# LoRA B matmuls placed between the tiles of a gate or up unit

**Profiler page.** The page is one execution under the profiler, slowest core; times in us unless marked ns, Lnnn a source line. Parts: engine busy times, 40 slices in busy tenths (PEclk is TensorE's granted clock), DMA queues, the critical chain, the costliest instruction groups (busy, mean ns, idle before and its releaser), DMA issues.

```text
span 1875.2 us, 28589 instructions
## 1 busy us (share of the span) xinstructions
PE 1848.1 (99%) x8352; PEld 1528.0 (81%) x8352; DVE 1458.3 (78%) x2871; ACT 604.7 (32%) x761; POOL 143.4 (8%) x269
## 2 busy tenths in 40 slices
PE   6999999999999999999999999999999999999998
PEld 5888888778888888778888888778888888787886
DVE  4888886886888885886888886886888886885653
ACT  4333333224333333224333333224333333222330
POOL 4000000010000000010000000000000000001010
PEclk8999999999999999999999999999999999999999
DMA  7555543444555544444555444444444444445652
GB/s 227 185 156 167 159 131 127 159 152 125 184 164 168 152 140 129 146 158 145 168 167 163 144 130 148 142 154 147 140 147 139 131 135 148 144 137 178 196 181 82
DMA packets 157060, 285.60 MB, mean 152 GB/s; under 512 B 16930, under 2 KB 97970, under 8 KB 156514
## 3 DMA queue, kind: packets, MB, share of 16 engines
q1 hardware_dynamic: 143906, 248.56, 41.7%
q0 software_dynamic: 13120, 36.71, 6.8%
HBM read 264.17 MB, written 44.11 MB: 164 GB/s over the span
## 4 chain that ended last, share of the span: by engine, by line
PE 96%; SPq 1%; issue 1%; DMA 1%; DVE 1%; ACT 0%; DVEq 0%; POOL 0%; ACTq 0%; POOLq 0%
PE out_ps L928 12%; PE out_ps L930 11%; PE out_ps L929 11%; PE gate_ps L928 9%; PE gate_ps L930 9%; PE up_ps L928 8%; PE gate_ps L929 8%; PE up_ps L930 8%; PE up_ps L929 8%; PE gate_ps L952 2%; PE t_ps L928 2%; PE up_ps L952 2%; PE t_ps L929 2%; PE t_ps L930 2%; PE t_ps L962 1%; PE out_ps L952 1%
## 5 line engine op out<-in xcount | busy, mean ns | idle before, releaser
L490 ACT ACTIVATE w_hi<-w_raw 128x1024 fp32r<-128x1024 f32 x320 | 336.8, 1053 | 496.1 <-PE gate_ps L952 216.5
L647 DVE TENSOR_TENSOR w_lo<-w_raw,w_hi 128x1024 fp32r<-128x1024 f32 x320 | 390.7, 1222 | 116.0 <-ACT w_hi L490 108.4
L744 DVE COPY_PREDICATED room<-q_mask,code_ps 128x256 f32<-128x256 uint8 (+1 forms) x840 | 361.8, 479 | 2.9
L928 PE MATMUL gate_ps<-x_hi,w_hi 128*128 128x512 f32 x704 | 282.1, 401 | 8.9 <-DVE x_lo L653 8.9
L928 PE MATMUL out_ps<-act_hi,w_hi 128*128 128x512 f32 x704 | 280.7, 399 | 0.0
L930 PE MATMUL gate_ps<-x_hi,w_lo 128*128 128x512 f32 x704 | 276.7, 393 | 0.0
L929 PE MATMUL gate_ps<-x_lo,w_hi 128*128 128x512 f32 x704 | 275.2, 391 | 0.0
L930 PE MATMUL out_ps<-act_hi,w_lo 128*128 128x512 f32 x704 | 274.6, 390 | 0.0
L929 PE MATMUL out_ps<-act_lo,w_hi 128*128 128x512 f32 x704 | 274.1, 389 | 0.0
L738 DVE TENSOR_SCALAR q_mask<-room,thr 128x256 uint8<-128x256 f32 (+1 forms) x840 | 272.0, 364 | 0.7
L928 PE MATMUL up_ps<-x_hi,w_hi 128*128 128x512 f32 x672 | 268.3, 399 | 0.0
(11 more groups left out here) (118 smaller groups left out, 2113.4 us busy)
## 6 DMA issues: line engine op xcount, KB each, us to landing
w_raw<-w_in SPq DMA_DIRECT2D x268, 512.0 KB, 3.5
b_raw<-bgu_gathered SPq DMA_DIRECT2D x264, 128.0 KB, 2.5
w_raw<-weff_scratch SPq DMA_DIRECT2D x32, 512.0 KB, 4.3
bgu_gathered<-bgu_in SPq DMA_DIRECT2D x32, 352.0 KB
x_scratch<-x POOLq DMA_DIRECT2D x32, 256.0 KB, 2.4
out<-x POOLq DMA_DIRECT2D x32, 256.0 KB, 2.7
ad_gathered<-ad_in SPq DMA_DIRECT2D x32, 192.0 KB
w_raw<-ad_gathered SPq DMA_DIRECT2D x12, 512.0 KB, 3.2
```

Source lines behind the costliest of these rows:

```text
L490: return nc.scalar.activation(dst, src, ACT.Copy)
L647: nc.vector.tensor_tensor(w_lo[:, c % SLOTS, :], w_raw[:, c % 2, :], f32(w_hi[:, c % SLOTS, :]), ALU.subtract).then_inc(w_split, 1)
L744: add(lambda: nc.vector.copy_predicated(target, q_mask[:, 2 * (i % 3) + chain, 0:width], code_of.to_broadcast([P, width])), after=0, befor ...
L928: mm(out_ap, w_hi_ap, m_hi, start=start, stop=False)
```

**Old kernel.**

| what | value |
|---|---|
| time, median of 3 runs | 1876.96 us (1876.0 to 1877.15) |
| span of the profiled execution | 1875.2 us |
| PE busy | 1848.1 us (99%) |
| DVE busy | 1458.3 us (78%) |
| ACT busy | 604.7 us (32%) |
| share of PE in the chain that ended last | 96% |
| 128-column matmuls of L952 into gate_ps and up_ps | 368 + 336 |

**Task.**

```python
def lora_add(base, inp, A, B):                 # A, B picked per sequence, rank 16
    t = einsum('bri,bni->bnr', A[idx], inp)
    return base + einsum('bor,bnr->bno', B[idx], t) * 0.5
gate = lora_add(x @ W_gate.T, x, A_gate, B_gate)        # 1024 -> 2752
up   = lora_add(x @ W_up.T,   x, A_up,   B_up)
act  = silu(gate) * up
x = x + lora_add(act @ W_down.T, act, A_down, B_down)   # 2752 -> 1024
x = x + x @ w_eff.T                                     # w_eff from the codebook
```

**Modification.** In `pair` and `pair_up`, the four LoRA matmuls of a unit no longer follow its last tile. One stands behind each of tiles 3, 4, 5 and 6 (counted from 0), so ahead of tiles 4 to 7, and the unit's last matmul is that of tile 7. The wait for `b_split` moves with the first of them. The number of matmuls is the same. The first pair of a group, its last unit and the down units keep their row.

```diff
-            def unit(slot, out_ap, moving, start=True, stop=False, tiles=KT, wait=None, mark=None):
+            def unit(slot, out_ap, moving, start=True, stop=False, tiles=KT, wait=None, mark=None, between=None):
...
+                    if between and k < tiles - 1:
+                        between(k)
...
+            def lora_between(out_tile, b_ap, t_ap, n_b):
+                def between(k):
+                    pair = k - (KT - 1 - NPAIR)
+                    if pair == 0:
+                        pe.wait_ge(b_split, n_b)
+                    if pair >= 0:
+                        mm(out_tile[:, pair * P:(pair + 1) * P], b_ap[:, pair, :], t_ap[:, pair, :], start=False, stop=False)
+                return between
...
-                unit(c % SLOTS, gate_ps[k % 2][:, :], x_moving)
-                pe.wait_ge(b_split, n_b + 2)
-                lora(gate_ps[k % 2], b_stack[:, :, 0:P], t_gu[:, 0, :, :]).then_inc(unit_done, 1)
+                unit(c % SLOTS, gate_ps[k % 2][:, :], x_moving, stop=True,
+                     between=lora_between(gate_ps[k % 2], b_stack[:, :, 0:P], t_gu[:, 0, :, :], n_b + 2)).then_inc(unit_done, 1)
...
-                unit(c % SLOTS, up_ps[k % 2][:, :], x_moving)
-                lora(up_ps[k % 2], b_stack[:, :, P:2 * P], t_gu[:, 1, :, :]).then_inc(unit_done, 1)
+                unit(c % SLOTS, up_ps[k % 2][:, :], x_moving, stop=True,
+                     between=lora_between(up_ps[k % 2], b_stack[:, :, P:2 * P], t_gu[:, 1, :, :], n_b + 2)).then_inc(unit_done, 1)
```

More of the change, by code:

```diff
@@ L968, in pair, with pair_up @@
                 pe.wait_ge(prod_done, q + 1)
-                unit(c % SLOTS, gate_ps[k % 2][:, :], x_moving)
-                pe.wait_ge(b_split, n_b + 2)
-                lora(gate_ps[k % 2], b_stack[:, :, 0:P], t_gu[:, 0, :, :]).then_inc(unit_done, 1)
-            def pair_up(base, c, k):
+                unit(c % SLOTS, gate_ps[k % 2][:, :], x_moving, stop=True,
+                     between=lora_between(gate_ps[k % 2], b_stack[:, :, 0:P], t_gu[:, 0, :, :], n_b + 2)).then_inc(unit_done, 1)
+            def pair_up(base, c, k, n_b):
                 pe.wait_ge(w_split, base + c + 1)
-                unit(c % SLOTS, up_ps[k % 2][:, :], x_moving)
-                lora(up_ps[k % 2], b_stack[:, :, P:2 * P], t_gu[:, 1, :, :]).then_inc(unit_done, 1)
+                unit(c % SLOTS, up_ps[k % 2][:, :], x_moving, stop=True,
+                     between=lora_between(up_ps[k % 2], b_stack[:, :, P:2 * P], t_gu[:, 1, :, :], n_b + 2)).then_inc(unit_done, 1)
             def ffn(g):
@@ L1010, in ffn @@
                         else:
-                            pair_up(base + i * 8, 4 + k, 1 + k // 2)
+                            pair_up(base + i * 8, 4 + k, 1 + k // 2, g * LN_B + q)
                 pe.wait_ge(w_split, base + U_M + 1)
```

**After the run.** Change in run time: +3.5%.

The changed kernel takes 1942.43 us (1938.16 to 1944.49) where the kernel before, beside it, takes 1876.74 us: ratio 1.0347, 95% interval 1.0335 to 1.0359. That is 65.7 us slower. The forecast was slower, 1908 us, at most 1918 us; the loss is twice the forecast one.

A forecast was written before the change was run, and what follows sets the result against it. TensorE was taken to bound the kernel, busy 99% of the span. 1877 us before, plus 34 for the wait for B, minus 3, gave 1908 us, range 1876 to 1918; slower by over 0.2% had chance 0.78.

The forecast's parts named there:

- the wait for B: In 80 gate units, TensorE was to stall for B, wanted after 12 large matmuls instead of 24: 80 x 0.42 = 34 us.
- Where B becomes ready: In the gate unit: VectorE's rest of B ends 3.13 us in, its chain hanging unmoved on the up unit's end.
- the term was -3 us: The sum's last term, -3 us, given without working; lone LoRA matmuls between large ones were expected to bring little gain.
- the price of a lone one: A LoRA matmul alone between large ones was expected to cost about the same 0.11 us as in the row.
- 80 equal stalls: Each of 80 gate units was counted with the same stall, about 0.42 us, 34 us in all.
- The stall of a steady gate unit: TensorE in a gate unit: 0.3 us waiting for B plus the signal and an exposed load, about 0.42 us.
- The strongest way to a time that is not slower: Loads of isolated LoRA matmuls are hidden, 34 us back, about 1876 us; within 0.2% had chance 0.10, faster 0.12.

**Why the prediction was right in direction and half as large as the loss.**

**The main cause is the wait for B, which the change moves to the middle of the gate unit.** B are the LoRA weights in `b_stack`, which ScalarE rounds and VectorE completes. The prediction named this wait, and it holds: with the wait alone moved ahead of tile 4 and every matmul where it was, the kernel took 1928.74 us against 1877.45, 51.3 of the 65.7 us. The other half alone, the LoRA matmuls one by one between the tiles on weights that need no wait, took 1891.59 us, 14.1 us more. Sum: 65.4 us. Three terms of the prediction's sum were wrong in size, and one of them in sign; together they make nearly all of the distance from 1908 to 1942 us.

**Where B becomes ready was read rightly.** The prediction took ScalarE's silu and rounding and VectorE's rest of B as a chain that hangs on the up unit's end, and put its end 3.13 us into the gate unit. It ended there after the change too (506.14 to 509.27). With B rounded and split ahead of silu and product, it was ready at 2.68 us, and the changed kernel fell from 1942.43 to 1902.27 us with TensorE's order untouched.

**That separated LoRA matmuls cost the same as a row was wrong: the term was -3 us and measured +14.1 us.** This is the largest miss, 17 us. The prediction took the price of a lone one from the row's average, 0.11 us, and gave no working for the -3. In an up unit of the changed kernel, from one lone matmul to the next took 503.70 - 502.88 = 0.82 us; three large ones at 0.227 us, their step in the undisturbed run of a unit, make 0.68, which leaves 0.14 us. The lone one takes 0.06 us to the next start, but the large one behind it then takes 0.28 to 0.30 us and the next two 0.23 to 0.24. Behind a row this settling comes once, behind four places four times: a unit's row cost 5.93 - 24 x 0.227 = 0.48 us in all, four lone ones 4 x 0.14 = 0.56. Most units took 6.01 us instead of 5.93, and 160 x 0.08 = 13 us. With the four in one row behind tile 3, on the same weights, the time was 1878.74 us, that of before within the measurement. So it is the separation that costs, not the place.

**The first gate unit of each group was not looked at: 80 equal stalls were assumed.** With the wait alone these four units took 9.12, 8.20, 9.81 and 9.81 us, and 7.58, 6.02, 6.03 and 6.02 us before: 36.94 - 25.65 = 11.3 us, where 4 x 0.42 = 1.7 us were counted. There ScalarE comes to B late. The timeline of ACT in the changed kernel, where the second group's first such unit starts at 478.43:

```profile
477.14 2.01 ACT L490 ACTIVATE w_hi<-w_raw 128x1024 fp32r<-128x1024 f32 x2
479.17 1.28 ACT L532 ACT_TABLE_LOAD   x1
480.46 0.60 ACT L532 ACTIVATE gated<-gate_ps 128x512 f32<-128x512 f32 x1
480.96 1.05 ACT L490 ACTIVATE b_stack<-b_raw 96x1024 fp32r<-96x1024 f32 x1
```

Two weight units and a table load stand ahead of silu and B, so B's rounding begins 2.5 us into the unit instead of 0.8. The timeline of a steady pair, from which the price was read, doesn't show this. In the third and fourth groups TensorE's granted clock also fell after the stall, to 0.53 and 0.55: their units took 9.81 us and the second group's, at 1.00, took 8.20, so some 3 of the 11.3 us went with the clock.

**The stall of a steady gate unit was mis-sized: 0.42 us foreseen, 0.51 us measured.** A steady gate unit is any but the first of a group. With the wait alone, most of them took 6.43 to 6.47 us instead of 5.93. The prediction put B 0.3 us behind the place of the matmul, and this held: with the wait alone, B ended at 503.69 + 1.22 = 504.91, where the matmul would have started at 504.60. For the signal and one exposed weight load it added 0.12 us, with no row of their price. Measured were 0.05 us from B's end to the matmul's start at 504.96, 0.11 us more on the step behind it, and the rest spread over the next steps. The timeline of TensorE's weight loads in the changed kernel, ahead of the first lone LoRA matmul of an up unit and of a gate unit:

```profile
502.66 0.19 PEld L965 LDWEIGHTS up_ps<-t_gu,b_stack 96*128 96x128 f32 x1
...
509.32 0.19 PEld L965 LDWEIGHTS gate_ps<-t_gu,b_stack 96*128 96x128 f32 x1 [0.69 <-DVE b_stack L660]
```

In the up unit the load begins with the matmul ahead, 0.22 us before its own matmul at 502.88, and a large one follows that after 0.06 us. Behind the wait, load and matmul begin together at 509.32, and the large one follows after 509.49 - 509.32 = 0.17 us. The Trainium skill, "TensorE: Matmul & The Clock Gate", section "Step-by-step: what each phase is for", says that a weight load is pulled ahead of matmuls in flight when it goes to the background buffer. The trace agrees in that the up unit's load runs 0.22 us ahead; that the buffer is what allows it, no run here shows. Weights are due here one matmul earlier than the matmul that reads them: with B rounded and split ahead of silu and product, B was ready 0.07 us ahead of the matmul, but behind the start of the matmul before, and most gate units still took 6.08 to 6.11 us instead of 6.01. Over the 76 steady gate units, the 0.09 us between 0.42 and 0.51 make some 7 us.

**The strongest way to a time that is not slower, that loads are hidden behind the neighbours and the price of a LoRA matmul halves, did not occur:** a lone one cost 0.14 us where the row's cost 0.48 / 4 = 0.12.

The sum with the measured terms: 33.6 us foreseen for the wait + 6.8 for the steady units + 9.6 for the first ones = 50.0 of the 51.3 us measured for the wait, and 14.1 for the separation, together 64 of the 65.7 us.

**What to carry to other kernels.**

When work is moved earlier in a unit, look at what the waits that move with it will meet: see when each operand is ready after the event that releases its buffer, compare that with the load of the weights and not with the matmul, and do so also for the first pass of a loop. Of short matmuls among long ones, time the row against the spread before choosing: here the row of four was cheaper by 14 us; other lengths and shapes were not run. If a change holds a reordering and a moved wait, time each half alone; here the halves added up and gave the cause at once.

**What the runs showed of the hardware that was not expected.**

A stall can cost more than its length. In the first gate unit of the third group of the changed kernel, TensorE's clock fell after the stall. Busy time by stretch (us of the stretch; PE, PEld, DVE, ACT and POOL busy with their counts; then granted clock, DMA share, GB/s):

```profile
910.67:913.30 2.63, 2.63 (x14) 2.12 (x13) 2.17 (x2) 2.60 (x4) 0.00 (x0) 1.00 0.17 25
913.30:915.55 2.25, 0.35 (x2) 0.00 (x1) 1.93 (x3) 1.75 (x4) 0.00 (x0) 1.00 0.71 259
915.55:916.53 0.98, 0.98 (x5) 0.80 (x6) 0.84 (x2) 0.78 (x1) 0.00 (x0) 0.91 0.27 52
916.53:919.62 3.09, 3.09 (x10) 2.51 (x9) 1.06 (x1) 0.00 (x0) 0.00 (x0) 0.50 0.83 287
919.62:922.00 2.38, 2.38 (x11) 1.51 (x10) 0.00 (x0) 0.00 (x0) 0.00 (x0) 0.97 1.04 224
```

After 2.25 us in which PE was busy for 0.35, and 0.98 us of work, the granted clock went to 0.50, the level of 1.2 GHz, for 3.1 us, while PE worked without a pause. This unit took 9.87 us; that of the second group, whose stall was as long (1.90 us idle in both) and whose clock stayed at 1.00, took 8.32 us. So the fall cost 1.55 us there. The fourth group's first gate unit went the same way (0.52 from 1350.3 to 1353.4, 9.87 us), and with the wait alone moved it was again these two (0.53 and 0.55, 9.81 us each) and not the second (1.00, 8.20 us). Why it came in these groups and not in the second stays open.
